# Head variance in an RWKV block: squares split into a rounded high part and a rest, two one-pass products for one fp32 product

**Trace summary.** How to read it: one execution, slowest core, us unless ns; L and a number is a source line. 1 busy time by engine, 2 the same in 40 slices (tenths; PEclk the granted TensorE clock), 3 DMA queues, 4 the chain that set the end, 5 groups by cost and what they waited for, 6 DMA issues and landing times.

```text
span 1075.5 us, 18234 instructions
## 1 busy us (share of the span) xinstructions
PE 973.8 (91%) x7232; PEld 734.7 (68%) x7232; DVE 717.5 (67%) x1441; ACT 500.7 (47%) x807; POOL 144.8 (13%) x106
## 2 busy tenths in 40 slices
PE   6889999999999999999999999999766399999992
PEld 2665786678677767767776776677545288888881
DVE  2775753793888488577938875794897446565541
ACT  3753752663475347337623843573361044444520
POOL 0003010000200010020001001100304103353522
PEclk9899999999999999999999999999787589999997
DMA  7008304002301410230042014002512254757643
GB/s 260 32 32 336 145 1 139 1 1 99 119 1 40 138 41 1 79 138 2 1 125 92 1 40 144 35 1 98 197 41 98 84 210 89 245 136 247 113 52 39
DMA packets 38978, 99.32 MB, mean 92 GB/s; under 512 B 5890, under 2 KB 6146, under 8 KB 34802
## 3 DMA queue, kind: packets, MB, share of 16 engines
q1 hardware_dynamic: 30034, 70.82, 19.1%
q0 software_dynamic: 8864, 27.40, 10.3%
HBM read 58.23 MB, written 35.78 MB: 87 GB/s over the span
## 4 chain that ended last, share of the span: by engine, by line
PE 63%; DVE 18%; ACT 8%; issue 4%; DMA 4%; SPq 1%; POOL 1%; ACTq 0%; DVEq 0%; POOLq 0%
PE bank L485 14%; PE bank L487 13%; PE bank L486 13%; PE bank L494 8%; PE bank L578 3%; DMA xw<-in_wcond 3%; PE bank L669 2%; PE bank L610 2%; ACT mix_hi L889 2%; DVE mixed_even L1175 2%; PE bank L655 2%; DVE zt L1377 2%; DVE mix_lo L1181 2%; ACT mixed_even L879 2%; PE bank L792 1%
## 5 line engine op out<-in xcount | busy, mean ns | idle before, releaser
L485 PE MATMUL bank<-mix_hi,p_hi 128*128 128x512 f32 x384 | 156.9, 408 | 12.6 <-DVE mix_lo L1181 8.3
L487 PE MATMUL bank<-mix_hi,p_lo 128*128 128x512 f32 x384 | 150.6, 392 | 0.0
L486 PE MATMUL bank<-mix_lo,p_hi 128*128 128x512 f32 x384 | 150.4, 392 | 0.0
L494 PE MATMUL bank<-xw 128*128 128x512 f32 x224 | 104.8, 605 | 3.0 <-DMA xw<-in_wcond 3.0
L1600 POOL TENSOR_TENSOR rdec<-kr,rpow 128x512 f32<-128x512 f32 x24 | 31.3, 1329 | 559.0 <-PE bank L578 473.1
L1331 DVE TENSOR_TENSOR att<-bank,decay 128x512 f32<-128x512 f32 x128 | 81.3, 681 | 22.2 <-PE bank L610 18.0
L485 PEld LDWEIGHTS bank<-mix_hi,p_hi 128*128 128x128 f32 x384 | 72.6, 189 | 34.3 <-DVE mix_lo L1181 13.4
L1650 POOL DMA_INDIRECT out_rows<-res,tok_i x32 | 68.3, 2134 | 142.3 <-DVE res L1548 135.0
L487 PEld LDWEIGHTS bank<-mix_hi,p_lo 128*128 128x128 f32 x384 | 72.4, 189 | 15.8
L486 PEld LDWEIGHTS bank<-mix_lo,p_hi 128*128 128x128 f32 x384 | 72.8, 190 | 12.6
L494 PEld LDWEIGHTS bank<-xw 128*128 128x128 f32 x224 | 39.8, 190 | 49.8 <-issue 41.0
(11 more groups left out here) (183 smaller groups left out, 2176.7 us busy)
## 6 DMA issues: line engine op xcount, KB each, us to landing
w_raw<-in_w SPq DMA_DIRECT2D x16, 1024.0 KB, 10.7
slots<-du POOLq DMA_DIRECT2D x8, 1032.0 KB
rows_sb<-slots SPq DMA_DIRECT2D x8, 1032.0 KB, 4.7
xw<-in_x SPq DMA_DIRECT2D x32, 256.0 KB, 3.0
xw<-in_wcond SPq DMA_DIRECT2D x32, 256.0 KB, 3.6
x1h<-in_x SPq DMA_DIRECT2D x8, 1024.0 KB, 4.9
out_rows<-x1h SPq DMA_DIRECT2D x8, 1024.0 KB
x1h<-x1h SPq DMA_DIRECT2D x16, 224.0 KB
```

What stands on the lines that cost most here:

```text
L485: pe.matmul(dst, lhs_hi, rhs_hi, start=start, stop=False)
L486: pe.matmul(dst, lhs_hi, rhs_lo, start=False, stop=False)
L487: return pe.matmul(dst, lhs_lo, rhs_hi, start=False, stop=stop)
L494: last = pe.matmul(dst[:], xw[:, 0, r, m * P:(m + 1) * P], xw[:, 1, r, :], start=r == 0, stop=r == KT - 1)
```

**Starting point.**

| | us |
|---|---|
| time, median of 3 runs | 1081.4 (1077.97 to 1082.67) |
| profiled execution, time / span | 1077.34 / 1075.5 |
| TensorE matmul busy | 973.8 (91%) |
| VectorE busy | 717.5 (67%) |
| ScalarE busy | 500.7 (47%) |
| block product (line 677), 64 passes, median of one | 0.592 |
| granted TensorE clock, mean | 0.958 |

**Task.**

```python
y = ys.transpose(1, 2, 0, 3, 4).reshape(Bv, H, Tv, N)
...
mean = y.mean(axis=-1, keepdims=True)
var = y.var(axis=-1, keepdims=True)
yn = (y - mean) / jnp.sqrt(var + EPS)
yn = yn * ln_w.reshape(1, 1, H, N) + ln_b.reshape(1, 1, H, N)
...
out = yn * g @ Wo.T
```

**Change tried.** The squares are read out of the bank twice by ScalarE: once in fp32 (`sq`) and once rounded to the fp32r type (`sq_hi`, a single buffer). VectorE subtracts one from the other (`sq_lo`, also fp32r), and TensorE adds up two products with the block matrix, which is itself copied to fp32r at the start. The subtraction stands behind the masks of the next chunk; for chunk 3 it is the first thing of the next body, and the product of chunk 3 moves from tile (1, 3) to tile (2, 1) of the V projection. The block matrix moves to the second table of constants, and the router's and the experts' small tiles share memory so that the new ones fit.

```diff
@@ -118,6 +118,7 @@
         ones = sb("ones", [P, P])
         lnwb = sb("lnwb", [P, 2, KT])
         eps = sb("eps", [P, 1])
+        blk = sb("blk", [P, P], F32R)
         maa_sb = sb("maa_sb", [P, 4, KT])
         maa_not = sb("maa_not", [P, 4, KT])
         rate_h = sb("rate_h", [P, 2, H])
...
@@ -170,7 +168,10 @@
 
         z_hi = sb_a("z_hi", [P, KT, T], F32R)
         yc = sb_a("yc", [P, 2, D])
+        with ExitStack() as overlaid:
+            sq_lo = overlaid.enter_context(nc.sbuf_tensor("sq_lo", [P, 2, D], F32R))
         sq = sb_a("sq", [P, 2, D])
+        sq_hi = sb_a("sq_hi", [P, D], F32R)
         x1h = sb_a("x1h", [P, KT + 2, D])
         du = sb_a("du", [P, KT, EW])
         rpow = sb_a("rpow", [P, KT, P])
...
@@ -251,6 +254,8 @@
         s_hev = sem("s_hev")
         s_dev = sem("s_dev")
         s_sq = sem("s_sq")
+        s_sqlo = sem("s_sqlo")
+        s_blk = sem("s_blk")
         s_ln = sem("s_ln")
         s_sd = sem("s_sd")
         s_lq = sem("s_lq")
...
@@ -673,8 +678,10 @@
 
             def variance(b, c):
 
-                pe.wait_ge(s_sq, b.at(8, 2 * c + 2))
-                pe.matmul(LOW[c % 2][:], blk, sq[:, c % 2, :], start=True, stop=True).then_inc(s_var, 1)
+                pe.wait_ge(s_sq, b.at(12, 3 * c + 3))
+                pe.wait_ge(s_sqlo, b.at(4, c + 1))
+                pe.matmul(LOW[c % 2][:], blk[:], sq_hi[:], start=True, stop=False)
+                pe.matmul(LOW[c % 2][:], blk[:], sq_lo[:, c % 2, :], start=False, stop=True).then_inc(s_var, 1)
 
             def cond_bank(b, m):
 
...
@@ -706,7 +713,7 @@
                         pe.wait_ge(s_pev, b.at(16, 4 * PR_ + m + 1))
 
                     def between_v(tt, m):
-                        if (b - 1).exists() and (tt, m) == (1, 3):
+                        if (b - 1).exists() and (tt, m) == (2, 1):
                             variance(b - 1, KT - 1)
 
                     def between_g(tt, m):
...
@@ -778,6 +785,7 @@
                         ins.then_inc(s_cond, 1)
             pe.wait_ge(s_cst, n_cst)
             pe.wait_ge(s_init, 2)
+            pe.wait_ge(s_blk, 1)
             attention_bodies(body)
 
 
...
@@ -855,6 +863,7 @@
                 act.activation(rpow[:, g, :], table_cst[:, C_Q:C_Q + P], ACT.Exp,
                                scale=rate_p[:, 1, g:g + 1]).then_inc(s_exp, 1)
             act.activation(wpow[:], rate_p[:, 1, :], ACT.Exp, scale=float(P)).then_inc(s_exp, 1)
+            act.activation(blk[:], table_cst[:, C_BLK:C_BLK + P], ACT.Copy).then_inc(s_blk, 1)
 
             def h_evac(b, m, src):
                 if m == 0:
...
@@ -1079,6 +1088,8 @@
                 act.wait_ge(s_pv, b.at(16, 4 * c + 4))
                 wait(act, s_z, b.at(16, 4 * (c - 1)))
                 act.activation(sq[:, c % 2, :], LOW[c % 2][:], ACT.Square).then_inc(s_sq, 1)
+                wait(act, s_var, b.at(4, c))
+                act.activation(sq_hi[:], LOW[c % 2][:], ACT.Square).then_inc(s_sq, 1)
                 act.activation(yc[:, c % 2, :], LOW[c % 2][:], ACT.Copy).then_inc(s_sq, 1)
 
             def deviation(b, c):
...
@@ -1331,6 +1343,11 @@
                 dve.tensor_tensor(att[:, i, :], HIGH[i][:], decay[:, i, :, :].rearrange("p h q -> p (h q)"),
                                   ALU.mult).then_inc(s_mask, 1)
 
+            def square_low(b, c):
+
+                dve.wait_ge(s_sq, b.at(12, 3 * c + 2))
+                dve.tensor_tensor(sq_lo[:, c % 2, :], sq[:, c % 2, :], sq_hi[:].bitcast(F32), ALU.subtract).then_inc(s_sqlo, 1)
+
             def k_decay(b, c):
                 dve.wait_ge(s_ktr, b.at(3, c + 1))
                 wait(dve, s_kv, b.at(3, c))
...
@@ -1380,6 +1397,8 @@
             def body(b):
                 now, before, last = b.exists(), (b - 1).exists(), (b - 2).exists()
                 lap = last and now
+                if before:
+                    square_low(b - 1, KT - 1)
                 if now:
                     mixed_tile(b, 4)
                     mixed_tile(b, 5)
...
@@ -1472,6 +1491,8 @@
                         mask(b, c, i)
                         if i == 0 and c < KT - 1:
                             k_decay(b, c)
+                    if c > 0:
+                        square_low(b, c - 1)
                     if c < KT - 1:
                         state_step(b, c)
                     if 0 < c < KT - 1:
```

More of the change, by code:

```diff
@@ L43 @@
 EXP_LN, GELU = "natural_log_exp_and_others", "gelu_and_others"
-C_ID, C_TRI, C_BLK = (128 * i for i in range(3))
-C_TAIL = 3 * 128
+C_ID, C_TRI = (128 * i for i in range(2))
+C_TAIL = 2 * 128
 C_PRI = C_TAIL + 1
@@ L52 @@
 CW = C_TRASH + 2 * KT
-C_LAG, C_GT, C_Q = (128 * i for i in range(3))
+C_LAG, C_GT, C_Q, C_BLK = (128 * i for i in range(4))
 def shape_constants():
@@ L60, in shape_constants @@
     one = np.ones((P, 1))
-    parts = [p == q, p < q, p // N == q // N,
+    parts = [p == q, p < q,
              P - 1 - p, one * (E - np.arange(E)), one * (CAP * np.arange(E)), B * T + KT * p + r,
              B * T + KT * p + r + 1, B * T + CAP + KT * p + r + 1,
-             np.maximum(q - p - 1, 0), q > p, q + 0 * p]
+             np.maximum(q - p - 1, 0), q > p, q + 0 * p, p // N == q // N]
     out = np.concatenate([np.asarray(x, np.float32) for x in parts], axis=1)
-    assert out.shape == (P, CW + 3 * 128)
+    assert out.shape == (P, CW + 4 * 128)
     return out
@@ L132, in build @@
         subj_sb = sb("subj_sb", [1, B], I32)
-        lg = sb("lg", [P, 8, KT, E])
-        rs = sb("rs", [P, 12, KT])
+        lg = sb("lg", [P, 7, KT, E])
+        rs = sb("rs", [P, 8, KT])
         cnt = sb("cnt", [P, E])
@@ L139, in build @@
         b1_sb = sb("b1_sb", [P, E, KT])
-        tok_f = sb("tok_f", [P, 2, KT])
-        tok_i = sb("tok_i", [P, 2, KT], I32)
-        gate_e = sb("gate_e", [P, 2, KT])
         p_hi = sb_a("p_hi", [P, 4, KT, D], F32R)
@@ L188, in build @@
         lq_alt = hs_flat[:, 2 * D:4 * D].rearrange("p (n t) -> p n t", n=2)
-        table_cst = yc[:, 0, 0:3 * P]
+        table_cst = yc[:, 0, 0:4 * P]
         vmean = sq[:, 0, 0:KT * H].rearrange("p (k h) -> p k h", k=KT)
@@ L207, in build @@
         b2_sb = sb_e("b2_sb", [P, 2, D])
+        tok_f = sb_e("tok_f", [P, 2, KT])
+        tok_i = sb_e("tok_i", [P, 2, KT], I32)
+        gate_e = sb_e("gate_e", [P, 2, KT])
         experts_memory.close()
@@ L214, in build @@
         tri = cst[:, C_TRI:C_TRI + P]
-        blk = cst[:, C_BLK:C_BLK + P]
         s_cst = sem("s_cst")
@@ L402, in _ @@
             sp.dma_start(cst[:], consts[:, 0:CW]).then_inc(s_cst, 16)
-            sp.dma_start(table_cst, consts[:, CW:CW + 3 * P]).then_inc(s_cst, 16)
+            sp.dma_start(table_cst, consts[:, CW:CW + 4 * P]).then_inc(s_cst, 16)
             sp.dma_start(rate_h[:, 1, :], decay_heads.to_broadcast([P, H])).then_inc(s_cst, 16)
@@ L1259, in after @@
                     dve.wait_ge(s_rt, b.at(NR, k))
-                L, S_, X_, EQ, CA, MK, PO, W_ = (lg[:, i, :, :] for i in range(8))
+                L, S_, X_, EQ, CA, MK, PO = (lg[:, i, :, :] for i in range(7))
+                W_ = CA
                 mx, cm, se, gate, pn, en, keep, slot = (rs[:, i, :] for i in range(8))
```

**Estimate beforehand.** TensorE was taken to bound the kernel where the change acts. Net losses of 16 us (batches 2 to 6), 2 us (batches 0 and 1) and about 4 us (last batch) made 22 us more: 1102 us, 8 times in 10 between 1088 and 1112.

**Effect.** The kernel now needs 2.5% more time.

| | before | after |
|---|---|---|
| time, median (range) | 1080.65 us (1077.97 to 1082.67, 4 runs) | 1108.39 us (1101.98 to 1111.78, 4 runs) |
| profiled span | 1075.5 us | 1100.2 us |
| TensorE matmul busy | 973.8 us (91%) | 967.1 us (88%) |
| VectorE busy | 717.5 us | 735.9 us |
| ScalarE busy | 500.7 us | 516.6 us |

The change makes the kernel slower, by a ratio of 1.0251 (95% interval 1.0199 to 1.0303). The prediction was 1102 us, between 1088 and 1112: the direction is right and the time lies in the range. The profiled execution of after took 1101.98 us at a mean granted clock of 0.956; the other three had 0.947 or 0.948 and took 1108 to 1112 us.

What follows compares the result with a forecast made beforehand.

Steps and rivals of the forecast that it cites:

- the last batch: Block products of the last batch, with no cond tile to hide behind: about 4 us more.
- the stall in the steady batches: Block product waiting for VectorE's subtraction behind the masks: about 3.3 us in each of batches 2 to 6.
- a small one at chunk 3: Chunk 3 of a steady batch: 0.2 us net, an estimate.
- the third activation: Added on ScalarE, about 0.6 us; eats up the 0.4 us saved on chunk 3's own product.
- the saving on TensorE: Block product as two one-pass products, 0.46 us for 0.86: 0.40 us saved, 32 times, 12.8 us.
- without stalls: Strongest opposing case: VectorE reaches the subtraction in time, 12.8 us kept, 1069 us; faster by over 0.5%: 0.09.
- the sum: Whole kernel: 22 us more, savings already taken off, giving 1102 us.
- up to batch 6: Stalls before the last batch: 16 us in batches 2 to 6, 2 us in batches 0 and 1.

**Why the prediction was right, and where its terms were off.**

**The main cause** is that TensorE's block product of chunk c-1 waits for a 0.68 us subtraction on VectorE that stands behind the four masks of chunk c: 40.4 us of waits in 25 places, half of that time in the last batch. The change lost 2.5% (1108.4 us against 1080.65). With the subtraction and its wait taken out it lost nothing (1076.9 us against 1077.4 for the kernel before beside it); with the whole change kept and only the subtraction moved ahead of the masks it lost 0.8% (1083.2 us against 1077.4). With VectorE instructions of the same length at the same places, for which nobody waited, it lost 0.5% (1082.7 us): so the work costs about a fifth of the loss and the wait the most of it. The Trainium skill, page Perfetto Trace Analysis, section Optimization Strategy, tells the reader to look at the gaps of the engine that is optimised for and find which semaphore ends them; here that leads straight to the subtraction. It adds that a gap which repeats regularly can mean too few buffers; the trace shows 1.8 to 2.1, 1.00 and 0.31 us in five of the seven batches that have cond tiles, and reordering one instruction, with no buffer added, ended them there.

**Right: the stall in the steady batches.** The forecast was a stall of 2.4 us at chunk 1, about 1.6 at chunk 2 and a small one at chunk 3, about 3.3 us more per batch in the end. Measured: 1.85, 1.00 and 0.31 us idle, and a period of 100.37 us against 97.31 (from one batch's first block product to the next one's), 3.06 more. With the shorter products taken off, the forecast was 2.0, 1.0 and 0.2 us; from the start of a cond tile to what follows the block product TensorE took 1.70 us more at chunk 1 (380.80 to 386.99 against 375.22 to 379.71) and 0.85 at chunk 2 (391.08 to 396.42 against 383.81 to 388.30). The two make up 2.54 us between the cond tiles of chunks 1 and 3 (20.13 against 17.59); the other 0.51 lie behind the scan and come from the third activation, as told below, and not from chunk 3's wait, since they are as large with the subtraction and its wait taken out. The waits were put too long, since VectorE's queue moved against TensorE's: it left the router 1.81 us after the start of chunk 1's cond tile (380.80 to 382.61) and not 2.23 (375.22 to 377.45). So 3.3 came close in part because too large a stall stood against too small a cost of the activation.

**Right in size, wrong in worth: the saving on TensorE.** The forecast took 0.40 us off for each of 32 products, 12.8 us, and held that without stalls the kernel would keep them and end at 1069 us. The queue does get shorter by 0.39 us (4.10 against 4.49 from a cond tile's start to what follows the product). The Trainium skill, page FP8 and Floating Point Precision, section TensorE Precision Notes, counts four passes for true fp32; the trace agrees roughly, with 0.86 us against 0.23 us for a one-pass product, a ratio of 3.7. But with no subtraction in the way the time was only equal to that of before. Two of a batch's four products, those of chunks 2 and 3, stand beside a chain of ScalarE and VectorE that runs from the last cond tile into the K projection, so that shortening them moves nothing: from the start of that cond tile to TensorE's wait in the R projection it is 36.44 us with the short products and 36.42 with the fp32 one, both with three activations. The other two gave 0.54 us (17.05 against 17.59 from chunk 1's cond tile to chunk 3's) and not 0.8: behind the scores of chunk 3 TensorE, now earlier, waits for ScalarE's deviation, and the step from the scores to the product behind them takes 1.37 us (387.25 to 388.62) instead of 1.10 (389.69 to 390.79). That TensorE's queue runs almost without a gap had been taken for TensorE on the path all the way.

**Underrated: the third activation.** The forecast set it against the 0.4 us of one product. It costs 0.5 us of each period by itself (from the last cond tile to the wait in the R projection, 36.42 against 35.93 us with the fp32 product and 36.44 against 35.95 with the two short ones), since it delays a mixed tile of the K projection on ScalarE, an engine busy 47% of the time. With the fp32 product of before and only this activation added the kernel took 1080.9 us against 1077.3; with the two short products and neither this activation nor the subtraction, 1074.3 us. So 0.54 us gained and 0.51 lost in each period made the even result without the subtraction.

**Mis-sized: the last batch.** About 4 us were forecast, and 8.0 came (114.93 against 106.90 from the third block product of batch 6 to the fourth of the last). There is no cond tile to hide behind, and ahead of the masks VectorE also has the Laplacian of batch 6, so the waits are 7.35, 6.07, 4.08 and 2.01 us. They cost less than their 19.5 us, since TensorE had waited 9.9 us there before as well: 4.0 for ScalarE's copy of y, 1.5 for a deviation, 4.4 for the k decay and the masks. Behind the last block product 1.95 us came back, which was not forecast; TensorE's wait for ScalarE ahead of the router is 1.2 us shorter there (2.92 against 4.15).

**Luck in the sum, and 6 us not foreseen.** The trace adds up to 24.7 us, of 22 forecast: 18.6 up to batch 6 against 18, 8.0 in the last batch against 4, and 1.95 back. That the profiled execution took 1102.0 us, just the time forecast, is in part luck: the sum stood on 1080 us for the kernel before, whose profiled execution took 1077.3. The other three of after took 1108 to 1112 us at a mean granted clock of 0.947 to 0.948 instead of 0.956. Where their clock was lower is open, since they have no trace; in the traces at hand it is lowest in the last batch and the router behind it.

**What to carry to other kernels.**

Before giving the bounding engine a new operand, find the place in the producer's queue at which it can be made, and what stands ahead of it there: with a 0.7 us instruction behind the masks and the decay the change lost 2.5%, with it ahead of them 0.8%. Then ask for each shortened instruction whether the path passes through it at that point; a busy share of 91% does not say so, and here half of the shortened products were off it. An instruction added to a half idle engine is not free where the path runs through that engine for a while.

**What the runs showed of the hardware.**

- Busy time understates a saving on TensorE: 64 passes of 0.592 us became 32 pairs whose rows say 0.47 and 0.40 us (medians). Matmul busy time fell by 6.7 us with the change and by 9.1 with the subtraction left out, while the queue's steps got shorter by an estimated 12.5 us, 32 times the 0.39 us read at a cond tile.
- The mean granted clock goes with the time between runs of the same changed kernel: with the subtraction ahead of the masks 0.954 went with 1080.6 us and 0.945 with 1088.1 us. With two activations and no subtraction it was 0.955 or more in the runs of 1069.6 to 1074.8 us and 0.946 to 0.949 in those of 1077.2 to 1080.4 us. In the kernel before, whose runs lie between 0.952 and 0.960, it goes less far: on one chip 0.955 went with 1076.1 and with 1080.4 us. So a part of the 0.5 and 0.8% of the two runs with added VectorE work may be clock and not work (0.945 to 0.957). In the profiled ones the lower clock is found mostly between 700 and 870 us, in the last batch and in the router behind it, where TensorE waits much. From 800 to 870 us the mean was 0.66 in the kernel before and 0.58 in the one with two activations, which lay at 0.946 over all: stretches at 2.4 GHz and at 1.2 GHz (from 850 to 860 us, where TensorE does nothing, both have 0.50).
- Rounding to fp32r cost ScalarE nothing to see: the rounded square of 128x512 elements took 0.59 us, the fp32 square 0.60 and the plain copy 0.59. VectorE's reduction of 128x512 to 128x4 took 0.676 us, as the subtraction (0.680).
